# Order of SyncE's round in a fused attention stage, and three stored parts of each head's q and k

### Which function is being tuned?

```python
q = (x @ Wq).reshape(b, n, 32, 16)                 # x is the layer norm of the running sum
k, v = jnp.split(ctx @ Wkv, 2, axis=-1)            # each to (b, 512, 32, 16)
q, k = apply_axial_rope(q, pos_map), apply_axial_rope(k, ctx_pos_map)
logits = jnp.einsum('bqhd,bkhd->bhqk', q, k) * 0.25
w = jax.nn.softmax(logits, axis=-1)
attn = jnp.einsum('bhqk,bkhd->bqhd', w, v).reshape(b, n, 512)
x = x + attn @ Wout + bout
```

### Which lines change?

The parts are stored in DRAM in the order in which a slot holds them, 48 rows for each head: the high part twice and the low part once. A pair of stores becomes six instead of four; a slot is loaded by four transfers instead of eight, of the same bytes together. SyncE's round is reordered: half of the loads, the store of the shift, the other half, the fetch and the store of reciprocals, and then the sending of the shift. VectorE turns the shift after two, not four, of the maxima of the quarter, and takes the reciprocals one quarter earlier.

```diff
-    return {"q": dram("q_split", [B * HEADS, 2 * HD, S], FP32),
-            "k": dram("k_split", [B * HEADS, 2 * HD, S], FP32)}
+    return {"q": dram("q_split", [B * HEADS, 3 * HD, S], FP32),
+            "k": dram("k_split", [B * HEADS, 3 * HD, S], FP32)}
...
-    LOADS = 8
+    LOADS = 4
+    PLACES = {"q": ((0, 1), (2,)), "k": ((0, 2), (1,))}
...
-    QK_STORES = 4
+    QK_STORES = 6
...
-    def load(self, sp, scr, g, s):
-
-        for half in range(2):
+    def load(self, sp, scr, g, s, halves=(0, 1)):
+
+        for half in halves:
             rows = 64 * half
-            for to, source, twice in ((self.kM[s], scr["k"], 2 * HD), (self.qS[s], scr["q"], 0)):
+            for to, source in ((self.kM[s], scr["k"]), (self.qS[s], scr["q"])):
                 heads = source[g * GROUP:(g + 1) * GROUP, :, :][half:GROUP:2]
-                pair = 0 if twice else HD
-                sp.dma_start(fp32(to[rows + pair:rows + pair + 2 * HD, :, :]),
-                             heads.rearrange("h r n -> r h n")).then_inc(self.kqv_in[s], DMA)
-                sp.dma_start(fp32(to[rows + twice:rows + twice + HD, :, :]),
-                             heads[:, 0:HD, :].rearrange("h r n -> r h n")).then_inc(self.kqv_in[s], DMA)
+                sp.dma_start(fp32(to[rows:rows + 3 * HD, :, :]), heads.rearrange("h r n -> r h n")).then_inc(self.kqv_in[s], DMA)
...
                     for part in (HI, LO):
-                        at = part * HD + r * SIDE
-                        sp.dma_start(to[:, at:at + SIDE, :], fp32(qk[:, n % RING, r, part, :])).then_inc(qk_out[n % RING], DMA)
+                        for place in early.PLACES["qk"[i]][part]:
+                            at = place * HD + r * SIDE
+                            sp.dma_start(to[:, at:at + SIDE, :], fp32(qk[:, n % RING, r, part, :])).then_inc(qk_out[n % RING], DMA)
...
-                    early.load(sp, scr, g + RING - 1, (g + RING - 1) % RING)
-                if g >= 4 and g % 2 == 0:
-                    fetch_rinv((g - 4) // 2)
+                    early.load(sp, scr, g + RING - 1, (g + RING - 1) % RING, (0,))
                 if g + 1 < GROUPS:
                     sp.wait_ge(shift_turned, g + 1)
                     early.store_shift(sp, g + 1)
+                if g + RING - 1 < GROUPS:
+                    early.load(sp, scr, g + RING - 1, (g + RING - 1) % RING, (1,))
+                if g >= 4 and g % 2 == 0:
+                    fetch_rinv((g - 4) // 2)
+                if g >= 3 and g % 2:
+                    store_rinv((g - 3) // 2)
+                if g + 1 < GROUPS:
                     early.send_shift(sp, g + 1, (g + 1) % RING)
                 if g:
                     store_out(g - 1)
                 if g >= 2 and g % 2 == 0:
                     fetch_pair((g - 2) // 2)
-                if g >= 3 and g % 2:
-                    store_rinv((g - 3) // 2)
...
-                        read_maxima(g + AHEAD, q)
+                        read_maxima(g + AHEAD, q, (0, 1) if q == 0 else range(GROUP))
                     if q == 0 and g + 1 < GROUPS:
                         turn_shift(g + 1)
-                    if q == 2 and g >= 3 and g % 2:
+                    if q == 0 and g + AHEAD < GROUPS:
+                        read_maxima(g + AHEAD, q, (2, 3))
+                    if q == 1 and g >= 3 and g % 2:
                         reciprocals((g - 3) // 2)
```

More of the change, by code:

```diff
@@ L2133, in _, with read_maxima @@
         def _(dve):
-            def read_maxima(g, q):
-                for h in range(GROUP):
+            def read_maxima(g, q, heads=range(GROUP)):
+                for h in heads:
                     dve.wait_ge(max_ready, ((g - AHEAD) * KT + q) * GROUP + h + 1)
```

### Where does the old version spend its time?

How to read it: one execution, slowest core, us unless ns; L and a number is a source line. 1 busy time by engine, 2 the same in 40 slices (tenths; PEclk the granted TensorE clock), 3 DMA queues, 4 the chain that set the end, 5 groups by cost and what they waited for, 6 DMA issues and landing times. The chain is left out here.

```text
span 1707.8 us, 24995 instructions
## 1 busy us (share of the span) xinstructions
PE 1563.8 (92%) x8240; PEld 1149.5 (67%) x8240; DVE 1054.1 (62%) x1916; ACT 790.5 (46%) x1264; POOL 603.7 (35%) x570
## 2 busy tenths in 40 slices
PE   6988699999959889888888889899999999999998
PEld 5777589999947653333233346668888888888886
DVE  5887722222239988888788856655555557545456
ACT  5654223233234529888788863443333333223232
POOL 1120113323237754554544343233233322333332
PEclk8999799999989979999899999999999999999999
DMA  8995326563255775555555421543324335422221
GB/s 276 340 364 199 111 92 248 197 247 109 74 182 184 240 184 143 125 119 116 121 114 112 110 77 66 181 140 118 132 82 133 121 154 224 167 78 78 76 69 50
DMA packets 127899, 254.20 MB, mean 149 GB/s; under 512 B 49232, under 2 KB 63184, under 8 KB 119072
## 3 DMA queue, kind: packets, MB, share of 16 engines
q1 hardware_dynamic: 121536, 232.16, 42.9%
q0 software_dynamic: 6240, 20.45, 3.6%
HBM read 284.02 MB, written 102.63 MB: 226 GB/s over the span
## 5 line engine op out<-in xcount | busy, mean ns | idle before, releaser
L1356 DVE TENSOR_REDUCE early_top<-r_ring 128x1 f32<-128x512 f32 x480 | 292.0, 675 | 49.8 <-PE r_ring L1365 49.6
L2121 ACT ACTIVATE r_probs<-r_st 128x1024 f32<-128x1024 f32 x256 | 249.3, 1030 | 44.1 <-PE r_st L2049 43.1
L48 PE MATMUL f_bank<-late_xnT,late_weights 128*128 128x512 f32 x1056 | 252.4, 391 | 0.0
L48 PEld LDWEIGHTS f_bank<-late_xnT,late_weights 128*128 128x128 f32 x1056 | 196.7, 188 | 41.0 <-issue 0.7
L2891 DVE TENSOR_TENSOR attn_rows<-attn_rows,f_bank 128x512 f32<-128x512 f32 x132 | 90.8, 688 | 195.0 <-PE f_bank L48 130.3
L48 PE MATMUL m_bank<-w_place,m_xT 128*128 x936 | 168.4, 329 | 3.0 <-DVE m_xT L1247 3.0
L2049 PE MATMUL r_st<-early_slots 50*128 50x512 f32 x384 | 131.8, 476 | 35.3 <-DMA early_slots<-shift_rows 33.8
L2885 ACT ACTIVATE attn_rows<-f_bank 128x512 f32<-128x512 f32 x132 | 79.0, 598 | 179.9 <-PE f_bank L56 125.8
L48 PEld LDWEIGHTS m_bank<-w_place,m_xT 128*128 128x128 f32 x936 | 153.6, 190 | 6.8 <-issue 3.6
L1962 POOL TENSOR_TENSOR r_outT<-r_outT,r_parts 128x512 f32<-128x512 f32 x96 | 123.7, 1288 | 91.4 <-ACT r_parts L2117 90.8
L3096 POOL TENSOR_TENSOR wout_split<-attn_rows,wout_split 128x512 fp32r<-128x512 f32 x66 | 85.7, 1299 | 186.5 <-ACT wout_split L3072 186.5
(11 more groups left out here) (343 smaller groups left out, 2841.8 us busy)
## 6 DMA issues: line engine op xcount, KB each, us to landing
w_place<-expert_split SPq DMA_DIRECT2D x72, 1408.0 KB
w_place<-expert_split SPq DMA_DIRECT2D x36, 1024.0 KB
late_w_dram<-late_weights SPq DMA_DIRECT2D x11, 1920.0 KB, 6.3
expert_split<-w_place SPq DMA_DIRECT2D x10, 1408.0 KB, 9.0
w_place<-expert_split SPq DMA_DIRECT2D x36, 384.0 KB
late_weights<-late_w_dram SPq DMA_DIRECT2D x11, 1024.0 KB, 5.0
late_weights<-late_w_dram SPq DMA_DIRECT2D x11, 896.0 KB, 4.8
early_slots<-y_rows SPq DMA_DIRECT2D x16, 512.0 KB, 7.8
```

The source lines that it names most:

```text
L48: last = nc.tensor.matmul(out, l, r, start=(i == 0), stop=(i == len(passes) - 1))
L1356: return nc.vector.tensor_reduce(self.top[g % 2][:, q, h:h + 1], bank[:], AXIS_X, ALU.max, negate=True)
L2121: nc.scalar.activation(probs[k][:, 2 * pair:2 * pair + 2, :], st_ps[pair][:], ACT.Exp, scale=SCALE).then_inc(exp_done, 1)
```

### What were the times without the change?

| | |
|---|---|
| time, median of 3 | 1711.93 us (1710.31 to 1714.41) |
| profiled execution, its span | 1709.58 us, 1707.8 us |
| TensorE, VectorE, ScalarE, GpSimd busy | 92%, 62%, 46%, 35% of the span |
| first and last matmul of the scores, 32 groups | 641.4 us, 1001.1 us |
| SyncE waiting for the stored shift before it sends it (L1382) | 114.4 us in 32 waits, the longest 5.7 us |
| from issue to landing of a load into a slot | 4.1 to 4.9 us, median of each kind, 8 for each slot |

### What happened to the run time?

Faster: a run takes 2.6% less time than it did.

The changed kernel takes 1666.01 us (median of 4 runs, 1663.32 to 1667.12) against 1711.12 us (median of 4); ratio 0.9737, 95% interval 0.9709 to 0.9764: 45 us faster, and below the range that was given. The profiled execution has a span of 1665.4 us.

The account below looks back on a forecast made before the run. The prediction took VectorE, at 10.05 us a group, as the bound on the attention stage. From 1711.9 us it took 32 us won there and added 2 us for the stores of q and k: about 1682 us, range 1671 to 1699.

Parts of the forecast that it names:

- the mechanism: In the attention stage, a shorter way for the shift cuts TensorE's wait for its landing, until VectorE binds.
- the main term: Time won in the attention stage by the shift landing earlier: 26 to 35 us, likeliest 32.
- the size of the win in the attention stage: Over 32 groups, 11.2 us each falls to 10.1 to 10.4 us: likeliest 32 us won, at most about 36.
- a floor that was set too high: VectorE's time per attention group: 16 maxima at 0.605 us, with transpose and a share of reciprocals, 10.05 us.
- a send that would still be late: The shift's send may wait for a reciprocal's store and the second half of loads; 2 us of 2.8 us kept.
- The reading behind it: TensorE's waits for the shift in the attention stage: 31 times, 39.0 + 33.8 = 72.8 us, 2.3 us a time.
- The rival: Shift's send stands behind second half of loads and reciprocals: nothing won, stores cost 6 us, 1718 us; slower 0.05.
- The stores of q and k: Six stores instead of four, 8.4 MB more, cost up to 6 us at that stage's end; 2 us counted.

### Why was the prediction wrong?

The forecast was 1682 us, 1671 to 1699 us; measured were 1666.0 us. The direction and the mechanism held, the main term was too small.

**Main cause.** The scores of a group could not start before its shift, the row maxima sent through DRAM, had landed, and in every second group it came late: SyncE sent it 7.2 us after its turn (VectorE's transpose of it), so that the group took 13.3 us where the others took 9.8 us. The change sends it 5.1 us after a turn that is itself two maxima, 1.2 us, earlier, and these groups take 9.9 us. TensorE's wait for the shift fell from 39.0 us (17 waits on its weight load) to 0.5 us, VectorE's idle time from 49.6 to 8.1 us, and the stage from 359.7 to 313.1 us. About half of the lateness came from one wait in SyncE's program order, for the rows of a finished group to land before they are fetched back: with this wait alone taken out of the kernel before, by fetching the rows of an older pair, the late groups took 11.5 us and the kernel 1685.9 instead of 1709.0 us.

The change leaves that wait in its place and shortens what comes behind it. Starting from the kernel before, the store of the shift put between the halves of the loads won nothing (1707.2 against 1707.3 us); with the turn after two instead of four maxima added it won about 30 us (1678.3 against 1709.0 us). Four transfers a slot instead of eight, alone, won 16 us (1690.9 against 1707.3 us). In the changed kernel the early turn undone alone cost 13 to 15 us (1678.6 us; ratio to the kernel before 0.9822 instead of 0.9737), and the merge of the transfers undone alone 11 to 14 us (1677.3 us; 0.9818).

**The step that failed: the size of the win in the attention stage.** It was put at 32 us, at most 36; it is 46.6 us, that is from 359.7/32 = 11.24 us a group down to 313.1/32 = 9.78 us, where 10.24 us had been counted. Of the 0.46 us missing for each group, 0.27 us are a floor that was set too high: 10.05 us for VectorE, from sixteen maxima at 0.605 us with the transpose and the reciprocals added at their listed lengths. Instructions that follow each other overlap (a transpose listed with 0.19 us holds the next maximum up by 0.13 us), and a group with a transpose takes 9.66 us from turn to turn, one with a reciprocal as well 9.86 us. The other 0.19 us were kept back for a send that would still be late, and in the changed kernel TensorE waits for it once, 0.5 us.

**The reading behind it.** The waits were taken as 31 of 2.3 us, one for each group, 72.8 us in all. The rows of the matmul (14 times, 33.8 us) and of the weight load (17 times, 39.0 us) are two queues of one engine that stand at the same event, so adding them counted the waits twice; there were 14 to 17 waits, and 13 of the matmul's 14 lie in every second group. This error pulls the other way: it offered more to win than there was, and only the floor kept it out of the sum. The trace of before also had the true floor in plain sight: the groups between took 9.83 us in the mean, 9.66 us at best.

**What held.** The store of the shift was to go out 2.8 us earlier in the late groups; in the mean it did: 1.80 - 0.23 = 1.57 us nearer to a turn that comes 1.2 us sooner. And VectorE binds now, busy 99.7 of 100 us.

**The rival.** The way to a slower end was a send held up behind the second half of the loads. It is real: with the store between the halves alone, the send of the late groups left 6.42 us after the turn instead of 7.19 us, but in twelve of the thirteen groups between, which hadn't waited before, TensorE now waited 0.26 to 0.76 us for the sent rows, and the time stayed. In the changed kernel both the early turn and the halved number of transfers are needed to keep TensorE from waiting: with the one or the other undone its waits for the shift are back, 16.6 and 15.7 us in all instead of 0.5 us.

**The stores of q and k.** Counted at 2 us. The stage began 4.6 us later, but 1.4 us of that stood there at the first product of q and k (493.3 and 494.7 us), before any of these stores. From that product to the first scores, the profiled executions of the five kernels with four stores a pair took 146.3 to 148.5 us, those of the three with six 149.3 to 151.3 us. The means, 147.9 and 150.6 us, put the cost at some 2.7 us, close to what was counted.

**Open.** The early turn alone on the kernel before was not run, nor was SyncE's old order in the changed kernel with the early turn kept. So it is not shown that the place of the store is needed beside the turn. The trace of before speaks for it: in 12 of the 13 late groups the store stood 0.77 to 4.58 us behind the turn, held by what SyncE issues first, so that an earlier turn by itself would hardly have moved it.

How much of the gain went by way of the clock no run separates either. In the trace of before, between 700 and 950 us, TensorE's granted clock was at the lower of its two levels (0.50, 1.2 GHz) in nine short stretches, 41 us together; each began during a wait for a late shift or within 2 us after it. One of them, with the stretch after it (the first busy time is TensorE's, the granted clock stands third from the end); the scores had started at 752.63 after a wait of 3.2 us:

```profile
753.00:756.40 3.40, 3.40 (x17) 0.98 (x15) 1.89 (x3) 1.99 (x3) 0.44 (x1) 0.50 0.67 186
756.40:776.00 19.60, 17.43 (x117) 6.34 (x119) 17.81 (x32) 17.38 (x22) 10.53 (x12) 1.00 0.51 107
```

After the change the clock is 1.00 from 656 to 976 us. Half of the 41 us, some 20 us, is an estimate of the most that these stretches can have cost TensorE. That the stage became 46.6 us shorter, with 38.5 us of waits gone, agrees with some cost of this kind, but does not show it.

### What carries over to other kernels?

Where one engine issues all transfers in program order, look for the wait that it keeps in front of others: here some 2 us for rows to land made the next round's loads and a small, urgent store late, and taking it away by reading older data won 19 to 23 us by itself (1685.9 against 1709.0 us, ratio 0.9889). That the rows were then the wrong ones makes it a measure of the wait and not a change to keep; the change won 45 us with the wait in place, by putting less behind it. A round trip through DRAM on the path is judged by when its last send lands, not by when its first store goes: an earlier store alone won nothing here (1707.2 against 1707.3 us). And before averaging waits over iterations, list the interval of each one; an alternation shows both the true floor and who is late.

### What did the runs show of the hardware?

A store of 16 KB that SyncE issued with little in front of it had landed, and let the send go, 1.94 to 2.5 us after its issue. In the late groups it took longer: 4.2 to 6.2 us before the change, 5.4 us in the mean, behind a slot's loads and the fetched rows of a pair, and 4.1 to 6.8 us, 5.8 us in the mean, with the store between the halves, where less is in front of it and more right behind. The Trainium skill, "DMA: Bandwidth & Descriptors", section "Anatomy of one DMA", puts the fixed cost of a transfer at about 2.0 us, fitted there for the transfers that GpSimd issues. The stores of SyncE with little around them agree with it here, with 1.94 us the shortest. That it is the bytes around it that cost the other 3 to 4 us is read from these means; no run varied them alone.
